# Preln attention and expert mixing: the tail's expert sums spread over ScalarE, TensorE and VectorE, and the jobs between the attention groups placed anew

## What was changed

Three things change.

- Tiles 5, 6 and 7 of the last batch are mixed in new ways. For tiles 5 and 7 ScalarE multiplies each expert's product by its gate (`product`) and writes it to a buffer of weights that is no longer used, TensorE adds up the eight by multiplying with the identity (`sum_products`), and VectorE adds the sum to `xs` once. Tile 5 no longer goes through `ymix` and GpSimd. Tile 6 stays on VectorE, in two running sums that alternate and are added at the end. The last tiles are stored one by one.
- VectorE no longer copies the logits from PSUM to SBUF: the `LOG` job now is the first half of the search for the two best, read from the bank.
- The jobs are placed anew over the whole kernel. Of `BESIDE` only the first and the last lists are shown here; it has 73 lists before and after.

```diff
+SUMMED = {NT - 3: range(E), NT - 1: range(E)}
+SUM_TILES = list(SUMMED)
...
 BEFORE = [
-    [("stats1", 0, 0), ("RB",), ("T1", 0, 0), ("norm1", 0, 0), ("norm1", 0, 1), ("stats1", 0, 1), ("Q", 0, 0),
-     ("K", 0, 0), ("T1", 0, 1), ("V", 0, 0), ("K", 0, 1), ("Q", 0, 1), ("MASK", 0, 0), ("REL",)],
+    [("stats1", 0, 0), ("REL",), ("RB",), ("stats1", 0, 1), ("norm1", 0, 0), ("T1", 0, 0), ("norm1", 0, 1),
+     ("Q", 0, 0), ("K", 0, 0), ("T1", 0, 1), ("V", 0, 0), ("K", 0, 1), ("U", 0, 0), ("U", 0, 1)],
 ]
 BESIDE = [
-    [("stats1", 1, 0), ("WT", 0)],
...
+    [("MASK", 0, 0), ("stats1", 1, 0), ("WT", 0)],
+    [("Q", 0, 1), ("M", 0), ("WT", 1), ("WT", 2), ("norm1", 1, 0)],
...
-    [("FF", 3, 3, 0), ("best", 7, 1), ("FF", 3, 3, 1)],
-    [("gates", 7)],
-    [("FF", 3, 4, 0), ("FF", 3, 4, 1)],
+    [("T2", 7), ("FF", 3, 2, 0)],
+    [("best", 7, 1), ("LOG", 7), ("FF", 3, 2, 1)],
+    [("tanh", 7), ("FF", 3, 3, 0), ("gates", 7)],
+    [("FF", 3, 3, 1)],
+    [("FF", 3, 4, 0)],
+    [("FF", 3, 4, 1), ("FF", 3, 5, 0)],
 ]
 AFTER = [
     [],
-    [("FF", 3, 5, 0)],
+    [],
+    [("T2", 8), ("SEL", 8), ("FF", 3, 5, 1), ("stats2", 8), ("LOG", 8), ("FF", 3, 7, 0), ("FF", 3, 7, 1)],
     [],
     [],
     [],
+    [("best", 8, 1), ("gates", 8), ("tanh", 8), ("SUM", 5), ("FF", 3, 6, 0), ("FF", 3, 6, 1), ("MIX",), ("SUM", 7)],
     [],
-    [("T2", 8), ("SEL", 8), ("stats2", 8), ("LOG", 8), ("best", 8, 0), ("best", 8, 1), ("gates", 8),
-     ("FF", 3, 5, 1), ("FF", 3, 6, 0), ("MIX",), ("FF", 3, 7, 0)],
     [],
-    [("tanh", 8), ("FF", 3, 6, 1), ("FF", 3, 7, 1)],
     [],
 ]
...
+        prod = wts[:, (len(ORDER) - 2) % WTS].rearrange("p j (c d) -> p (j c) d", d=D)
+        sums = [score[SCORE_BANKS - 1], o_acc]
...
-            for u in range(2 * B - 4, LAST):
+            for u in range(2 * B - 4, LAST - 1):
                 store(u)
-            sp.wait_ge(last_done[0], 1)
-            sp.dma_start(out[B - 1, (NT - 2) * P:(NT - 1) * P], xs[:, B - 1, NT - 2]).then_inc(stored, 16)
-            sp.wait_ge(stored, 16 * (LAST + len(LAST_TILES)))
+            for t in range(NT - 4, NT - 1):
+                if t in last_done:
+                    sp.wait_ge(last_done[t], 1)
+                else:
+                    sp.wait_ge(tile_done, NT * (B - 1) + t + 1)
+                sp.dma_start(out[B - 1, t * P:(t + 1) * P], xs[:, B - 1, t]).then_inc(stored, 16)
+            sp.wait_ge(stored, 16 * (LAST - 1 + 4))
...
+            def sum_products(t):
+
+                i = SUM_TILES.index(t)
+                for j in HEADS:
+                    wait_weighed(pe, ORDER[-1], j)
+                pe.wait_ge(gated, LAST + 1)
+                for k, e in enumerate(SUMMED[t]):
+                    if t in LAST_TILES:
+                        pe.wait_ge(scaled_products, k + 1)
+                    elif 2 * e % E == 0:
+                        wait_drained(pe, ("FF", B - 1, t, 2 * e // E))
+                    ins = quarters(sums[i][:, 0:D], ident[:], prod[:, i * E + e],
+                                   start=k == 0, stop=k == len(SUMMED[t]) - 1)
+                ins.then_inc(summed, 1)
...
-                for job in bank_jobs(jobs):
-                    job_pe(job)
+                for job in jobs:
+                    if job[0] == "SUM":
+                        sum_products(job[1])
+                    elif job[0] in BANKED:
+                        job_pe(job)
...
+            def product(t, e):
+                c = e % (E // 2) * D
+                ins = act.activation(prod[:, SUM_TILES.index(t) * E + e], bank_of(("FF", B - 1, t, 2 * e // E))[:, c:c + D],
+                                     ACT.Identity, scale=gates[:, t, e:e + 1])
+                return ins
...
+                elif kind == "FF" and job[1] == B - 1 and job[2] in SUM_TILES and job[2] not in LAST_TILES:
+                    wait_filled(act, job)
+                    act.wait_ge(gates_ready, LAST)
+                    act.wait_ge(pv_done, len(ORDER) - 1)
+                    half = range(job[3] * E // 2, (job[3] + 1) * E // 2)
+                    for e in half:
+                        ins = product(job[2], e)
+                    drained_by(ins, job)
+                elif kind == "MIX":
+                    act.wait_ge(gates_ready, LAST + 1)
+                    for e in SUMMED[NT - 1]:
+                        if 2 * e % E == 0:
+                            wait_filled(act, ("FF", B - 1, NT - 1, 2 * e // E))
+                        product(NT - 1, e).then_inc(scaled_products, 1)
...
                 elif kind == "LOG":
-                    b, tiles = rows_of(args, 1)
-                    wait_filled(dve, job)
-                    ts = slice(tiles[0], tiles[-1] + 1)
-                    drained_by(dve.tensor_copy(lg[:, 0, ts].rearrange("p t e -> p (t e)"), bank_of(job)[:, 0:E * len(tiles)]), job)
+                    take_best(args[0], 0)
                 elif kind == "best":
-                    take_best(*args)
+                    take_best(args[0], 1)
                 elif kind == "gates":
                     mix_gates(*args)
-                elif kind == "FF" and args[:2] not in [(B - 1, t) for t in LAST_TILES]:
+                elif kind == "FF" and args[:2] not in [(B - 1, t) for t in last_done]:
                     b, t, part = args
                     if NT * b + t >= 2:
                         dve.wait_ge(tile_done, NT * b + t - 1)
                     scale_experts(job, ymix[:, t % 2])
                 elif kind == "MIX":
                     mix_last()
+                elif kind == "SUM":
+                    i = SUM_TILES.index(args[0])
+                    dve.wait_ge(summed, i + 1)
+                    dve.tensor_tensor(xs[:, B - 1, args[0]], xs[:, B - 1, args[0]], sums[i][:, 0:D], ALU.add)\
+                        .then_inc(last_done[args[0]], 1)
...
             def mix_last():
-                done = dict.fromkeys(LAST_TILES, 0)
+                t, done = NT - 2, [0, 0]
+                total = [xs[:, B - 1, t], xn1[:, 0]]
                 for e in range(E):
-                    for t in LAST_TILES:
-                        job = ("FF", B - 1, t, 2 * e // E)
-                        if 2 * e % E == 0:
-                            wait_filled(dve, job)
-                        if e > 0:
-                            dve.wait_ge(dve_step, done[t])
-                        c = e % (E // 2) * D
-                        ins = dve.scalar_tensor_tensor(xs[:, B - 1, t], bank_of(job)[:, c:c + D], gates[:, t, e:e + 1],
-                                                       xs[:, B - 1, t], ALU.mult, ALU.add)
-                        if e + 1 < E:
-                            step[0] += 1
-                            ins.then_inc(dve_step, 1)
-                            done[t] = step[0]
-                        else:
-                            ins.then_inc(last_done[LAST_TILES.index(t)], 1)
+                    job = ("FF", B - 1, t, 2 * e // E)
+                    if 2 * e % E == 0:
+                        wait_filled(dve, job)
+                    c, acc = e % (E // 2) * D, total[e % 2]
+                    product, gate = bank_of(job)[:, c:c + D], gates[:, t, e:e + 1]
+                    if e == 1:
+                        ins = dve.tensor_scalar(acc, product, gate, None, ALU.mult)
+                    else:
+                        if e > 1:
+                            dve.wait_ge(dve_step, done[e % 2])
+                        ins = dve.scalar_tensor_tensor(acc, product, gate, acc, ALU.mult, ALU.add)
+                    step[0] += 1
+                    ins.then_inc(dve_step, 1)
+                    done[e % 2] = step[0]
+                dve.wait_ge(dve_step, step[0])
+                dve.tensor_tensor(total[0], total[0], total[1], ALU.add).then_inc(last_done[t], 1)
...
-                    wait_drained(dve, ("LOG", u))
+                    job = ("LOG", u)
+                    logits = bank_of(job)[:, 0:E * n].rearrange("p (t e) -> p t e", e=E)
+                    wait_filled(dve, job)
                     if u == 0:
                         dve.wait_ge(rank_set, E)
-                    for t in tiles:
-                        ins = dve.max(top[:, 0, t], lg[:, 0, t])
+                    for k, t in enumerate(tiles):
+                        ins = dve.max(top[:, 0, t], logits[:, k])
                     then_wait(ins)
-                    for t in tiles:
-                        dve.scalar_tensor_tensor(lg[:, 1, t], lg[:, 0, t], top[:, 0, t, 1:2], rank[:], ALU.is_ge, ALU.mult)
+                    for k, t in enumerate(tiles):
+                        dve.scalar_tensor_tensor(lg[:, 0, t], logits[:, k], top[:, 0, t, 1:2], rank[:], ALU.is_ge, ALU.mult)
                     ins = dve.tensor_tensor(gap[:, ts], top[:, 0, ts, 0], top[:, 0, ts, 1], ALU.subtract)
 
                     dve.wait_ge(scaled, SCALES.index(((u,), 1)) + 1)
                     then_wait(ins)
```

(96 more changed lines are left out.)

## What the kernel has to compute

```python
x = x + attn(layernorm(x))        # x: 4 batches x 1024 rows x 128, 8 heads of 16
x = x + ffn(layernorm(x))

# attn: Q, K, V, U = silu(x @ W...); scores = Q K^T + relative bias, / sqrt(16), causal and key mask;
#       out = (silu(scores) @ V) * silu(U)            (no softmax)
# ffn:  logits = x @ w_gate.T; the two best of 8 experts get softmax gates, the others 0
for e in range(8):
    y = y + gates[:, e:e + 1] * ((x @ w_in[e].T) @ w_out[e].T)
```

## The kernel as it stood

| | |
|---|---|
| median of 3 runs | 286.43 us (283.73 to 287.03) |
| the profiled execution | 283.42 us, span 281.5 us |
| PE busy | 264.1 us (94%) |
| VectorE (DVE) busy | 233.2 us (83%) |
| ScalarE (ACT) busy | 215.9 us (77%) |
| GpSimd (POOL) busy | 143.8 us (51%) |
| chain that ended last | PE 53%, DVE 29%, ACT 8%, issue 5%, POOL 3% |

### Profiler output for the unedited kernel

The page is one execution under the profiler, slowest core; times in us unless marked ns, Lnnn a source line. Parts: engine busy times, 40 slices in busy tenths (PEclk is TensorE's granted clock), DMA queues, the critical chain, the costliest instruction groups (busy, mean ns, idle before and its releaser), DMA issues.

```text
span 281.5 us, 8503 instructions
## 1 busy us (share of the span) xinstructions
PE 264.1 (94%) x3176; PEld 125.9 (45%) x3176; DVE 233.2 (83%) x778; ACT 215.9 (77%) x407; POOL 143.8 (51%) x222
## 2 busy tenths in 40 slices
PE   7599799999998999999999999999999899999991
PEld 5344454555654534343334444333444345554440
DVE  6368544773589998898999979979999989999977
ACT  2677999969876999579989899797767649878600
POOL 6453230331001979485983253569494187286754
PEclk9999999999999999999999999999999999999998
DMA  4797216985931015960169400498890010010011
GB/s 116 168 307 201 77 33 200 222 209 198 224 83 41 1 18 168 238 143 2 43 196 225 104 0 7 155 218 207 231 236 5 2 38 2 2 37 2 10 31 37
DMA packets 27911, 31.23 MB, mean 111 GB/s; under 512 B 3032, under 2 KB 16856, under 8 KB 27872
## 3 DMA queue, kind: packets, MB, share of 16 engines
q1 hardware_dynamic: 24320, 28.28, 39.7%
q10 hardware_dynamic: 3552, 2.43, 3.3%
HBM read 20.73 MB, written 9.98 MB: 109 GB/s over the span
## 4 chain that ended last, share of the span: by engine, by line
PE 53%; DVE 29%; ACT 8%; issue 5%; POOL 3%; DMA 1%; SPq 0%; DVEq 0%; ACTq 0%; POOLq 0%
PE jobp L653 20%; DVE score L943 18%; PE score L628 15%; PE o_acc L644 15%; DVE ymix L1047 4%; ACT wts L808 3%; PE jobp L686 2%; ACT xn L820 2%; ACT wts L806 1%; DVE xs L1061 1%; DVE stats L982 1%; PE jobp L742 1%; PE jobp L722 1%; DMA xs<-in_L_attn_x 1%; POOL ymix L570 1%
## 5 line engine op out<-in xcount | busy, mean ns | idle before, releaser
L806 ACT ACTIVATE wts<-score 128x512 f32<-128x512 f32 (+1 forms) x172 | 98.1, 590 | 32.5 <-DVE score L943 28.5
L943 DVE TENSOR_TENSOR score<-score,bias_near 128x256 f32<-128x256 f32 (+3 forms) x288 | 112.8, 467 | 10.0 <-PE score L628 9.8
L570 POOL TENSOR_TENSOR ymix<-ymix 128x512 f32<-128x512 f32 (+2 forms) x90 | 74.3, 826 | 40.6 <-DVE ymix L1047 35.6
L808 ACT ACTIVATE wts<-score,far 128x512 f32<-128x512 f32 x120 | 74.0, 705 | 7.4 <-DVE score L943 6.8
L644 PE MATMUL o_acc<-wts,v_pad 128*32 128x512 f32 (+3 forms) x864 | 77.1, 458 | 1.3 <-issue 1.0
L653 PE MATMUL jobp<-mm_e,xn2T 128*32 128x512 f32 x480 | 60.0, 593 | 1.3 <-ACT uT L860 1.1
L628 PE MATMUL score<-q_stack,k_stack 64*128 64x256 f32 (+3 forms) x336 | 50.4, 355 | 0.9 <-ACT wts L806 0.4
L628 PEld LDWEIGHTS score<-q_stack,k_stack 64*128 64x128 f32 x336 | 31.1, 184 | 33.2 <-issue 28.3
L1047 DVE TENSOR_TENSOR ymix<-jobp,gates 128x512 f32<-128x512 f32 x60 | 40.5, 685 | 6.2 <-PE jobp L653 5.4
L644 PEld LDWEIGHTS o_acc<-wts,v_pad 128*32 128x32 f32 x864 | 20.8, 108 | 30.3 <-issue 15.3
L558 POOL TENSOR_TENSOR v_pad<-v_s,kmask 128x256 f32<-128x256 f32 x16 | 9.8, 630 | 42.8 <-ACT v_s L853 21.0
(11 more groups left out here) (104 smaller groups left out, 257.4 us busy)
## 6 DMA issues: line engine op xcount, KB each, us to landing
k_stack<-rows_dram SPq DMA_DIRECT2D x24, 256.0 KB, 5.2
q_stack<-rows_dram SPq DMA_DIRECT2D x24, 256.0 KB, 6.8
rows_dram<-k_hi SPq DMA_DIRECT2D x12, 256.0 KB
xs<-in_L_attn_x SPq DMA_DIRECT2D x7, 256.0 KB, 7.8
out<-xs SPq DMA_DIRECT2D x7, 256.0 KB, 6.0
bias_near<-bias_dram SPq DMA_DIRECT2D x4, 384.0 KB, 7.1
rows_dram<-k_lo SPq DMA_DIRECT2D x6, 256.0 KB
rows_dram<-q_hi SPq DMA_DIRECT2D x6, 256.0 KB
```

The costliest lines, as they stand in the source:

```text
L570: then_wait(pool.tensor_tensor(y[:, 0:n], y[:, 0:n], y[:, n:2 * n], ALU.add))
L806: act.activation(weights, score[bank][:, 0:n], ACT.Silu, scale=HD ** -0.5).then_inc(weighed[bank], 1)
L808: act.activation(weights, score[bank][:, 0:n], ACT.Silu, bias=far[:, h:h + 1], scale=HD ** -0.5)\
L943: ins = dve.tensor_tensor(score[bank][:, c + near:c + n], score[bank][:, c + near:c + n], bias, ALU.add)
```

## Measured

Faster: a run takes 0.89% less time than it did.

The changed kernel takes 282.64 us (median of 17 runs, 281.05 to 283.38) where the kernel before, run beside it, takes 284.7 us (17 runs, 283.03 to 287.03). The ratio is 0.9911, with a 95% interval of 0.9887 to 0.9935: 0.9% faster. It is estimated from all executions of both kernels and so is not exactly the quotient of the two medians, which is 0.993.

What follows compares the result with a forecast made beforehand. Up to about 220 us TensorE bounds the kernel, at the end VectorE. Terms of 1.0, 0.7 and 0.6 us sum to 2.3 us, plus 0.3 us for small waits: 286.4 - 2.6 = 283.8 us, range 281.0 to 286.8.

Steps and rivals of the forecast that it cites:

- 1.0 us behind the last gates: From last gates to last sum: 3.8 us instead of 4.8 us, with tile 7 on ScalarE and tile 6 beside it.
- 0.6 us at the start: At the start: statistics of the second half's norm ahead of the first norm cut ScalarE's 1.70 us wait, 0.6 us won.
- TensorE bounds the middle, so the copies don't count: Up to about 220 us: TensorE, busy 39.59 of 40.00 us, bounds the kernel; the logit copies that go are VectorE's.
- New places for the jobs in the middle win next to nothing: Up to about 220 us: placing jobs anew where TensorE bounds the kernel can win next to nothing.
- 0.7 us ahead of the last gates: Ahead of the last norm: tile 5's first half (0.69 us) leaves VectorE, unit 7's search moves earlier; 0.7 us won.
- The other side, V masked late: First product with V: waits if GpSimd's relative bias (3.75 us) lands late; with new collisions among moved jobs, 288 us.

Runs made afterwards that it cites:

- the first four experiments: Changed kernel with old tail (283.79 us), old placement (300.02), tile 5 back on VectorE and GpSimd (281.38), key mask first (283.36); kernel before beside them: 285.2 us.

## Afterwards

### Why the prediction came out right, and where its steps failed

The prediction said 283.8 us, 2.6 us below the 286.43 us known then (median of three), from three terms: 1.0 us behind the last gates, 0.7 us ahead of them and 0.6 us at the start, with 0.3 us for small waits. The time is 282.64 us, 2.06 us below the 284.7 us (17 executions) of the kernel before, run beside it. The range holds it, but that the sum comes near is luck: the level of before was 1.7 us too high, two of the three terms did not come as described, and the gain from the logit copies was put at nothing. In some executions of either kernel the mean clock granted to TensorE was 0.989 or less (in traces of such executions it fell to half near 21 us), in others 0.99 or more, called full below; the two are kept apart.

The main cause of the gain lies ahead of the tail, and its largest part that was isolated is that VectorE no longer copies the logits. With the copies put back alone the changed kernel took 283.92 us, 1.28 us more. With the whole new tail put on the kernel before alone, the time did not move: ratio 1.0012 (0.9968 to 1.0055). The new tail brings something only together with the new placement: with the old tail put back alone the changed kernel took 283.79 us, 1.15 us more.

- *TensorE bounds the middle, so the copies don't count.* This is the step that failed. TensorE's busy share of 39.59 us in 40 was taken for the bound; VectorE had 38.42 us in the same 40, and of the chain that ended last in the kernel before two lines of VectorE alone hold 59% of that stretch (180 to 220 us: adding the bias 47.6%, scaling experts 11.5%). With the copies back, 1.6 us of VectorE, the last attention output came 1.15 us later in the traces at equal clock (268.97 and 270.12 us). The Trainium skill says that matmul busy time is a bad metric for how close a kernel is to roofline, because matmuls are pipelined ("Trainium Kernel Development and Optimization", Performance Expectations). The trace agrees: copies that TensorE doesn't execute made everything later, also between 154 and 169 us, where TensorE is shown busy for 15.00 of 15.00 us in the changed kernel and the delay still grew from 0.31 to 0.54 us. More than half of it (0.65 of 1.15 us) comes behind 209 us.
- *New places for the jobs in the middle win next to nothing.* At the full clock this holds. The last attention output stands at 268.65 us before, and at 268.15 and 267.66 us in two kernels with the new placement and without the copies (the changed kernel with its old tail, and with tile 5 back on VectorE and GpSimd): 0.50 and 0.99 us less, which is no more than what the copies are worth. Where the clock fell the placement won more, as told below.
- *1.0 us behind the last gates.* Failed. It is 4.83 us from gates to the last sum where it was 4.86 us. ScalarE's product was taken too dear (0.41 us; eight take 2.18 us, 0.27 us each) and TensorE's sum too cheap (0.14 us for one expert; 64 matmul records take 1.93 us for eight, 0.24 us each). Above all TensorE was taken to be free. It has the products of tiles 5, 7 and 6 and two sums to do, and is on the chain from 270.62 to 278.79 us. With tile 5 alone back on VectorE and GpSimd VectorE's last addition came 3.32 us behind the gates and GpSimd's 4.03 us behind them. The sum of tile 5 on TensorE thus costs about what the sum of tile 7 brings. That kernel took 281.38 us; at the full clock it was 0.55 us faster than the changed one (281.19 against 281.74 us).
- *0.7 us ahead of the last gates.* The size holds: from the end of the last product with V to the gates it is 5.35 us instead of 6.06 us. The reason was only part of it. It isn't enough to take tile 5's first half off VectorE: with the new tail but this half still behind the last product with V, that stretch was 6.44 us (271.32 to 277.76) and nothing was won, since TensorE's transposes of the output waited for the bank that this half filled. It must stand ahead of that product, so that the bank is free in time.
- *0.6 us at the start, by earlier statistics.* The mechanism failed. The first scores start at 16.24 us, as before. What was won came later: at a full granted clock the first gated output stands at 41.30 and 40.82 us (the changed kernel with its old tail, and with tile 5 back, both with the changed kernel's start), where before it stood at 42.15, so 0.85 to 1.33 us. In the kernel before TensorE waited from 28.1 us on for a small copy that stood behind ScalarE's weights:
```profile
29.42 1.08 PE L653 MATMUL jobp<-woutT,win_s 128*32 128x128 f32 x32 [1.30 <-ACT wg_c L879]
```
  With that copy (`CM` of the gate weights) placed three lists later, the wait is not among those of the changed kernel. How much of the gain it is was not run by itself.
- *The other side, V masked late.* At the full clock TensorE did wait for it, 0.90 us, a loss inside the gain: with the key mask put first again, the two executions at full clock took 280.4 and 280.6 us, where the changed kernel's took 281.74 us. Across all ten the median was 283.36 us, since the clock fell in eight of them, and at half the clock TensorE is so late there that it hardly waits. Nothing like the 288 us of that side came.

The parts add up in the traces that had the same mean clock, 0.988, with the clock at 0.50 from 22 to 26 us. The kernel before with the new tail spans 284.4 us, the changed kernel with copied logits 282.3, the changed kernel 281.1. So there the placement is worth 2.1 us and the logits 1.2 us. The placement's part is won at the start, 2.13 us up to the first attention output (45.15 to 43.02 us); by the last output 1.29 us of it are left, and 0.81 us come behind it.

At the full clock the shares are others. The same three kernels took 283.93 us (seven executions), 283.18 us (six) and 281.74 us (nine): the logits are worth 1.44 us and the placement 0.75 us. So the copies cost about the same at either clock, and the placement pays mostly where the clock falls at the start. These are few executions, and why the old start loses more under the fallen clock stays open.

### What to carry to other kernels

A busy share near 1 of pipelined matmuls doesn't prove that TensorE is the bound. If another engine is above 0.9 in the same stretch, price its small instructions in full, since taking away 1.6 us of copies brought over 1 us here. When work is moved to an idle engine in a tail, lay out that engine's whole queue behind the last dependence first, the stores' queue too: moving the second tile of two as well brought nothing, as its sum on TensorE cost what the first one's had won. Compare executions at like clocks: of the 1.26 us by which one median lay below another here, 0.55 us was left. And an operand read straight from PSUM holds its bank to the last reader, so the readers have to be placed anew with it; the same searches in the old places took 300 us.

### What the runs showed of the hardware

The granted clock of TensorE differs from execution to execution of one kernel, and the time goes with it. In the changed kernel the trace shows it at 0.50 from 21 to 27 us, in the profiled execution of the kernel before nowhere ahead of its last slice. Stretches of the changed kernel:
```profile
14.00:18.00 4.00, 4.00 (x36) 1.46 (x28) 1.47 (x4) 2.31 (x4) 0.00 (x0) 1.00 1.01 298
18.00:20.00 2.00, 1.35 (x16) 0.76 (x17) 2.00 (x5) 1.77 (x3) 1.51 (x1) 1.00 0.94 303
20.00:22.00 2.00, 2.00 (x28) 1.54 (x30) 1.40 (x5) 1.87 (x5) 2.00 (x2) 0.70 0.99 333
22.00:24.00 2.00, 1.93 (x13) 0.56 (x10) 1.22 (x4) 0.84 (x2) 1.42 (x3) 0.50 1.01 260
```
At 0.50 eight matmul records of 512 columns take 1.93 us, at 1.00 they take 1.04 us. "TensorE: Matmul & The Clock Gate" of the Trainium skill has the same two levels, 1.2 and 2.4 GHz (What's actually happening), and the trace agrees. What came ahead of the fall was a gap of TensorE (1.35 us busy in 2.00). The kernel before has the same gap and kept its clock in the profiled execution:
```profile
18.00:20.00 2.00, 1.35 (x7) 0.77 (x6) 2.00 (x5) 1.81 (x4) 2.00 (x2) 1.00 0.98 308
20.00:22.00 2.00, 2.00 (x16) 1.29 (x16) 1.63 (x5) 1.87 (x4) 1.97 (x2) 1.00 0.95 284
```
What decides it stays open. Its price is plain: the changed kernel took 283.05 us at a mean clock of 0.988 (median of eight executions) and 281.74 us at 0.994 or more (nine); the kernel before, in the 19 executions beside the first four experiments, took 286.50 us at 0.989 or less (eleven) and 283.85 us at 0.993 or more (eight).

ScalarE multiplied a 128x128 block from PSUM by a scale of each row in 0.27 us apiece (eight in 2.18 us), while the same kind of activation from SBUF, with a bias of each row too, takes 0.41 us apiece (four in 1.65 us). Whether the source or the bias makes the difference was not run.
